# A depthwise-convolution mixer on eight cores: 64 channels of 8 images a core in place of 32 channels of 16

### What does this kernel compute?

```python
v = _gn(x)                                    # 32 groups of 4 channels, per image
x3 = _dwconv(v, w3, b3, 1)
x5 = _dwconv(v, w5, b5, 2)
x7 = _dwconv(v, w7, b7, 3)
x_cat = jnp.concatenate([x3, x5, x7], axis=1)
x_out = jnp.einsum('bchw,oc->bohw', x_cat, w_pw) + b_pw[None, :, None, None]
g = jnp.mean(x_out, axis=(2, 3))              # needs all 128 channels of the image
h = _mish(g @ w_a1.T + b_a1)
weights = jax.nn.softmax(h @ w_a2.T + b_a2, axis=1)
x_stack = jnp.stack([x3, x5, x7], axis=1)
out = x + jnp.einsum('bk,bkchw->bchw', weights, x_stack)
```

### What was edited?

A core takes 64 channels of 8 images. The gate's 128 channels of 8 images are 8 tiles of rows, not 16 (of which 4 are the core's own, as before). Two rows of the image belong to a slab instead of four being shared between 8-row blocks: a partition of the output now stands for a strip of two rows and one of 8 images. A channel is two matmuls of 192 columns (its lower and its upper slab), two channels share a PSUM bank (a pair), and there are 32 pairs. The banded matrices have 12 instead of 10 columns for each channel and image column, and there are 64 channels of them. The turned slabs are copied to `xT` as they come, so that the weight load of a channel reads it with a step of 16 elements; the reordering of the pixels is done when VectorE normalises. x is loaded once more, in the output's layout, to SBUF (`x_own`), GpSimd adds the mixed bias to it, the mix is added on chip, and `out` is only written. `shift` is as before, for the groups 2 and 3.

```diff
-NQ = 4
-BHALVES = CORES // NQ
-BC = B // BHALVES
-OC = C // NQ
-
-NBQ = P // OC
-NJ = BC // NBQ
+HALVES = 2
+IQ = CORES // HALVES
+BC = B // IQ
+OC = C // HALVES
+
+
+RC = P // BC
+NR = C // RC
+OWN = OC // RC
+NJ = 4
+NQ = NR // NJ
...
+PAIR = 2
+STRIPS = H // PAIR
+SLABS = STRIPS + 2
-BAND_SLOTS = [(-3, 1), (1, 1), (-1, 0), (1, 2), (-3, 2)]
-NS = PAIR * len(BAND_SLOTS)
+BAND_SLOTS = [(-3, 0), (-3, 1), (-3, 2), (1, 0), (1, 1), (1, 2)]
+ROLE = NK * PAIR
+NS = 2 * ROLE
+PAIRS = OC // 2
+PAIRS_IN_OCTET = OCTET // 2
+PAIRS_IN_GROUP = RC // 2
-EVICTED = 18
-UNITS = [(0, 4), (4, 4), (14, 4), (18, 4), (22, 2), (8, 6), (24, 4), (28, 2), (30, 2)]
+EVICTED = 16
+UNITS = [(0, 4), (4, 4), (8, 4), (12, 4), (16, 4), (20, 4), (24, 4), (28, 2), (30, 1), (31, 1)]
+EVICTED_UNITS = 4
+X_PIECES = ((0, 16), (16, 32))
-GROUPS = (((0, 0), (0, 1), (0, 2), (0, 3)), ((0, 4), (0, 5), (0, 6), (0, 7)), ((1, 0), (1, 1), (1, 2), (1, 3)),
-          ((1, 4), (1, 5), (1, 6), (1, 7)), ((0, 8), (1, 8)))
+GROUPS = (range(0, 4), range(4, 8), range(8, 12), range(12, 16), range(16, 18))
+ONCE = (range(0, 8, 2), range(8, 16, 2), range(16, 18, 2))
+SETS = (slice(0, 1), slice(1, 2), slice(2, 4), slice(4, 8))
+ACT_ROWS = (4, 5)
-SETS = ((slice(0, 1), slice(0, 1)), (slice(0, 1), slice(1, NJ)), (slice(1, 3), slice(0, NJ)), (slice(3, 4), slice(0, NJ)))
...
-        stage = sb("stage", [P, NQ, NJ, PIX])
-        xn = sb("xn", [P, XN_SLOTS, XN_LEN])
-        xT = sb("xT", [P, OC, 2, WINDOWS * BC])
-        y_own = sb("y_own", [P, 12, N0])
+        rows = sb("rows", [P, NR, PIX])
+        xn = sb("xn", [P, OWN, XN_LEN])
+        xT = sb("xT", [P, OWN, SLABS * BC, RC])
+        y_own = sb("y_own", [P, EVICTED, N0])
+        x_own = sb("x_own", [P, PAIRS, P])
+        mix = sb("mix", [P, EVICTED, P])
-        mix = stage[:, 0, :, :].rearrange("p j x -> p (j x)").rearrange("p (c x) -> p c x", x=P)
...
+        def conv_bank(pair):
+            return pair % CONV_BANKS + (CONV_BANKS * (pair // CONV_BANKS % 2) if pair >= EVICTED else 0)
...
+        def slabs_at(group):
+
+            return xT[:, group, :, :].rearrange("p (s b) c -> p s (b c)", b=BC)
...
+            src = ps[:, bank, 0:n * P].rearrange("p (n x) -> p n x", x=P)
+            copy(slabs_at(group)[:, slabs.start:slabs.stop:slabs.step, :], src).then_inc(done, 1)
...
+        def store(engine, u):
+
+            first, n = UNITS[u]
+            engine.dma_start(t["out"][:, first:first + n, :], x_own[:, first:first + n, :]).then_inc(stored, 16)
...
+            def load_rows(r):
+                if r in HALVED:
+                    sp.dma_start(rows[:, r, 0:PIX // 2], t["x_rows"][r, :, 0:PIX // 2]).then_inc(half_in, 16)
+                    sp.dma_start(rows[:, r, PIX // 2:PIX], t["x_rows"][r, :, PIX // 2:PIX]).then_inc(rows_in[r], 16)
...
+                    sp.dma_start(rows[:, r, :], t["x_rows"][r, :, :]).then_inc(rows_in[r], 16)
...
+            load_rows(0)
+            sp.dma_start(packs["pack_b"][:, :], t["pack_b"][:, :]).then_inc(pack_b_in, 16)
             load_bands(0)
+            load_rows(1)
+            load_rows(2)
+            load_rows(3)
+            load_bands(1)
+            load_rows(4)
+            load_rows(5)
+            load_rows(6)
+            load_rows(7)
+            load_bands(2)
+            sp.dma_start(packs["pack_g"][:, :], t["pack_g"][:, :]).then_inc(gate_in, 16)
+            load_bands(3)
+            load_x(0)
+            load_bands(4)
+            shift(2)
             load_x(1)
-            load_x(2)
-            load_bands(1)
-            load_x(3)
-            sp.dma_start(packs["pack_g"][:, :], t["pack_g"][:, :]).then_inc(gate_in, 16)
-            load_bands(2)
-            shift(2)
-            load_bands(3)
-            sp.wait_ge(feats_ready[1], FEATS)
-            sp.wait_ge(stat_ready[1], 1)
-            sp.wait_ge(rest_ready[1], 1)
-            sp.dma_start(x_kept[:, 0:KEPT_FROM, :], t["x_tiles"][:, 0:KEPT_FROM, :]).then_inc(x_kept_in, 16)
-            sp.dma_start(x_kept[:, KEPT_FROM:, :], t["x_tiles"][:, OC - KEPT_FROM:OC, :]).then_inc(x_kept_in, 16)
             shift(3)
-            sp.dma_start(t["out"][:, KEPT_FROM:OC - KEPT_FROM, :],
-                         t["x_tiles"][:, KEPT_FROM:OC - KEPT_FROM, :]).then_inc(out_filled, 16)
-            for n_done, u in enumerate(STORED_ORDER):
-                first, n = UNITS[u]
-                sp.wait_ge(x_added, n_done + 1)
-                sp.dma_start(t["out"][:, first:first + n, :], x_at(u)).then_inc(stored, 16)
-            sp.wait_ge(stored, 16 * len(STORED_ORDER))
-            sp.wait_ge(accumulated, 16 * len(DMA_ADDED))
+            load_bands(5)
+            load_bands(6)
+            load_bands(7)
+            for u in range(EVICTED_UNITS, len(UNITS)):
+                sp.wait_ge(mixed, u + 1)
+                store(sp, u)
+            sp.wait_ge(stored, 16 * len(UNITS))
...
+            def normalise(r, halves=((0, H),)):
+
+                dve.wait_ge(neg_mean_ready[set_of(r)], 1)
+                dve.wait_ge(scale_ready[set_of(r)], 1)
+                for top, bottom in halves:
+                    to = xn[:, r, PAD * W + top * W:PAD * W + bottom * W]
+                    nc.vector.tensor_scalar(to.rearrange("p (h w o) -> p h o w", o=OCT, w=OCT_W),
+                                            pixels[:, r, top:bottom, :].rearrange("p h (o w) -> p h o w", w=OCT_W),
+                                            neg_mean[:, r:r + 1], scale[:, r:r + 1], ALU.add, ALU.mult).then_inc(normed, 1)
...
+            def add_bias(u):
+
+                first, n = UNITS[u]
+                for piece, (begin, end) in enumerate(X_PIECES):
+                    if begin <= first < end:
+                        pool.wait_ge(x_in[piece], 16)
+                pool.wait_ge(bias_mixed, BMIX)
+                x = x_own[:, first:first + n, :].rearrange("p c (o x) -> p (c o) x", o=2)
+                nc.gpsimd.tensor_tensor(x, x, bmix[:, 2 * first:2 * (first + n)].unsqueeze(2).broadcast_to((P, 2 * n, SPX)),
+                                        ALU.add).then_inc(biased, 1)
+
+            def add_mix(u):
+
+                first, n = UNITS[u]
+                pool.wait_ge(biased, u + 1)
+                pool.wait_ge(mixed, u + 1)
+                x = x_own[:, first:first + n, :]
+                nc.gpsimd.tensor_tensor(x, x, mix[:, first:first + n, :], ALU.add).then_inc(x_added, 1)
...
+            for u in range(len(UNITS)):
+                add_bias(u)
+                if 0 < u <= EVICTED_UNITS:
+                    add_mix(u - 1)
...
+            for u, (first, n) in enumerate(UNITS):
+                if u < EVICTED_UNITS:
+                    dve.wait_ge(evicted, first + n)
+                    dve.wait_ge(weighed, u + 1)
+                else:
+                    dve.wait_ge(biased, u + 1)
+                    dve.wait_ge(conv_done, first + n)
+                    add_and_go_on(u, 0)
+                add_and_go_on(u, 1)
+                add_branch(u, 2).then_inc(mixed, 1)
...
+            for u in range(EVICTED_UNITS):
+                weigh(u)
+            for u in range(EVICTED_UNITS):
+                act.wait_ge(x_added, u + 1)
+                store(nc.scalar, u)
...
-            def between(c, n):
-
-                at = (c, n)
+            def between(pair, n):
+
+                at = (pair, n)
                 if at == (0, 3):
                     group_means(1)
                 if at == (1, 1):
...
                     turn(1, 1)
                 if at == (4, 0):
                     turn(1, 2)
-                if at == (4, 3):
+                if at == (4, 2):
                     turn(1, 3)
-                if at == (5, 3):
+                if at == (5, 0):
                     turn(1, 4)
-                if at == (7, 2):
+                if at == (5, 2):
+                    group_means(2)
+                if at == (6, 1):
+                    group_vars(2)
...
                     turn(2, 0)
                 if at == (8, 2):
                     turn(2, 1)
                 if at == (9, 0):
                     turn(2, 2)
+                if at == (10, 0):
+                    turn(3, 0)
                 if at == (10, 2):
-                    group_means(2)
+                    turn(3, 1)
+                if at == (11, 0):
+                    turn(3, 2)
                 if at == (11, 1):
-                    group_vars(2)
+                    group_means(3)
                 if at == (11, 3):
-                    turn(3, 0)
-                if at == (12, 3):
-                    turn(3, 1)
-                if at == (13, 2):
-                    turn(3, 2)
+                    group_vars(3)
                 if at == (12, 0):
                     hidden_weights()
-                if at == (12, 1):
-                    group_means(3)
-                if at == (13, 0):
-                    group_vars(3)
-                if at == (14, 1):
-                    gather_means(0)
-                if at == (15, 1):
```

(207 more changed lines are left out.)

842 lines of the change are left out of this document (284 added, 558 removed).

### Where does the old version spend its time?

The page is one execution under the profiler, slowest core; times in us unless marked ns, Lnnn a source line. Parts: engine busy times, 40 slices in busy tenths (PEclk is TensorE's granted clock), DMA queues, the critical chain, the costliest instruction groups (busy, mean ns, idle before and its releaser), DMA issues.

```text
span 73.7 us, 1341 instructions; the slowest of 8 cores (71.1 to 73.7 us)
## 1 busy us (share of the span) xinstructions
PE 60.0 (81%) x426; PEld 56.1 (76%) x426; DVE 49.7 (67%) x112; ACT 43.9 (60%) x114; POOL 36.4 (49%) x66
## 2 busy tenths in 40 slices
PE   4999949959899499979999999999999999920000
PEld 4999829949797499969797986899999999910000
DVE  2971259987705999986999693649888488992000
ACT  3983224764399949999958231367975999400000
POOL 7900033997499998899991980000000599220000
PEclk9999999999999999999999999999999999998555
DMA  0699999999999999999699968969540079999950
GB/s 8 222 266 252 296 309 299 310 345 378 291 300 336 363 261 347 367 296 358 227 232 164 205 212 208 206 273 253 87 120 16 0 74 136 148 225 193 217 125 21
DMA packets 7622, 16.48 MB, mean 224 GB/s; under 512 B 832, under 2 KB 3392, under 8 KB 7488
## 3 DMA queue, kind: packets, MB, share of 16 engines
q1 hardware_dynamic: 6608, 14.71, 68.6%
q0 software_dynamic: 864, 1.57, 14.3%
q10 hardware_dynamic: 144, 0.13, 0.6%
HBM read 13.20 MB, written 3.67 MB: 229 GB/s over the span
## 4 chain that ended last, share of the span: by engine, by line
DMA 25%; PE 21%; DVE 17%; SPq 15%; ACT 7%; issue 4%; DVEq 1%; ACTq 0%
DMA stage<-x_rows_dram 25%; PE ps L1247 18%; SPq L450 8%; ACT stage L554 7%; SPq L432 7%; DVE stage L1018 5%; DVE bn L800 3%; DVE bands L917 3%; DVE feats L857 2%; DVE sums L883 1%; DVE feats L866 1%; PE ps L1087 1%; PE ps L1090 1%; PE ps L1076 1%; DVE stage L1034 0%
## 5 line engine op out<-in xcount | busy, mean ns | idle before, releaser
L1247 PE MATMUL ps<-bands,xT 128*128 128x192 f32 (+1 forms) x256 | 41.1, 306 | 0.0
L1247 PEld LDWEIGHTS ps<-bands,xT 128*128 128x128 f32 x256 | 36.5, 189 | 0.5
L800 DVE BATCH_NORM_STATS2 bn<-stage 128x6 f32<-128x512 f32 x24 | 15.5, 682 | 4.2 <-DMA stage<-x_rows_dram 4.2
L789 POOL DMA_DIRECT2D out_dram<-stage x6 | 5.5, 1258 | 15.4 <-DMA out_dram<-x_tiles_dram 14.0
L1123 PE MATMUL ps<-pack_b_sb,xn 128*128 128x128 f32 x54 | 8.0, 275 | 2.9 <-DVE xn L842 1.4
L1123 PEld LDWEIGHTS ps<-pack_b_sb,xn 128*128 128x128 f32 x54 | 6.1, 140 | 4.0 <-issue 3.5
L417 ACT COPY xT<-ps 128x512 f32<-128x512 f32 (+2 forms) x12 | 6.0, 497 | 2.6 <-PE ps L1123 2.5
L1256 PE MATMUL ps<-ones_sb 128*128 128x128 f32 x36 | 6.7, 371 | 1.0 <-POOL ones_sb L646 1.0
L656 POOL TENSOR_TENSOR scale<-var_eps,minus_half 128x1 f32<-128x1 f32 (+3 forms) x4 | 4.2, 1060 | 6.2 <-DVE var_eps L831 6.1
L1256 PEld LDWEIGHTS ps<-ones_sb 128*128 128x128 f32 x36 | 6.5, 283 | 1.0 <-POOL ones_sb L646 1.0
L1018 DVE SCALAR_TENSOR_TENSOR stage<-ps,wt,stage 128x256 f32<-128x256 f32 (+1 forms) x10 | 5.9, 590 | 0.8 <-ACT stage L554 0.6
(11 more groups left out here) (98 smaller groups left out, 72.4 us busy)
## 6 DMA issues: line engine op xcount, KB each, us to landing
stage<-x_rows_dram SPq DMA_DIRECT2D x12, 512.0 KB, 14.4
out_dram<-x_tiles_dram SPq DMA_DIRECT2D x1, 1536.0 KB, 13.4
bands<-bands_dram SPq DMA_DIRECT2D x8, 140.0 KB, 10.1
stage<-x_rows_dram SPq DMA_DIRECT2D x4, 256.0 KB, 11.0
stage<-x_rows_dram SPq DMA_DIRECT2D x1, 1024.0 KB, 9.3
out_dram<-stage POOLq DMA_DIRECT2D x4, 256.0 KB, 7.0
bands<-bands_dram SPq DMA_DIRECT2D x8, 110.0 KB, 10.5
xT<-xT SPq DMA_DIRECT2D x2, 288.0 KB, 3.9
```

What stands on the lines that cost most here:

```text
L789: nc.gpsimd.dma_start(t["out"][:, first:first + n, :], mix[:, first:first + n, :], accum_op=ALU.add).then_inc(accumulated, 16)
L800: last = nc.vector.bn_stats(bn6[:, q, j, half, :], x_slot(q)[:, j, half * 512:half * 512 + 512])
L1247: ins = nc.tensor.matmul(pairs[:, :, places, :], xT[:, c, parity, m * BC:m * BC + P], rhs, start=(n == 0), stop=(n == 3))
```

### How long did it take before?

| what | value |
|---|---|
| time, median of 3 runs | 76.8 us (76.74 to 79.17) |
| the profiled execution: span from first to last instruction, slowest core | 73.7 us (cores: 71.1 to 73.7) |
| busy: TensorE matmul / weight load / VectorE / ScalarE / GpSimd | 60.0 / 56.1 / 49.7 / 43.9 / 36.4 us |
| DMA moved by that core | 16.48 MB, mean 224 GB/s |
| first and last convolution matmul (from the timeline) | 14.15 us and 64.98 us |
| gate weights ready (from the timeline) | 49.4 us |
| last arithmetic instruction ends | 66.85 us |

### What was expected?

TensorE was taken as the bound: start 13.7, convolution 42.7 and other work 11.9 put the last matmul near 68.3 us; 3.9 to the end gives a 72.2 us span, plus 3.1 makes 75.3 us, between 72.6 and 79.2.

### Faster or slower?

Slower: a run takes 24.4% more time than it did.

The changed kernel takes 95.84 us (median of 4 runs, 95.66 to 96.32), the kernel before in the same comparison 77.81 us; the ratio is 1.244 (95% interval 1.230 to 1.257): slower by 24%. The forecast was 75.3 us, at most 79.2. Ratios are taken from undisturbed runs alone and medians from all runs, which matters for one experiment, whose median of 87.65 us stands above its undisturbed runs (85.62 and 86.22 us).

The account below looks back on a forecast made before the run.

Parts of the forecast that it names:

- the term: TensorE's convolution: 256 records of 192 columns cost 42.7 us, 6.4 us more than the 36.3 us before.
- strongest way to slower: Convolution: strided weight loads no longer hide, or GpSimd's bias additions hold PSUM banks; 0.02 us a record, 5 us, 80 us.
- Mixing is no bound: Mixing after the gate: the gate is known sooner, near 44 us, so mixing does not limit the time.
- a way to hold back these banks: GpSimd's bias additions might delay the PSUM banks that pairs from 24 on wait for; no separate size given.
- 14.5 us of other work becomes 12: TensorE's convolution stretch: halved row work removes statistics matmuls and most waits for late tiles; 14.5 us becomes about 12.
- The start and the end: Convolution begins about 0.5 us sooner, at 13.7 us; last matmul to the end takes 3.9 us against 8.7.

### Why was the prediction wrong?

The prediction was 75.3 us, faster; the kernel takes 95.84 us, slower by 24%.

**The cost of a matmul was taken from another way of reading its weights. This is the main cause.** The prediction priced the convolution, 256 records of 192 columns, at 42.7 us, a little under the old 0.142 us a record scaled up by its columns. With weights read from neighbouring addresses that price is right: 0.167 us a record, 42.7 us. But the change reads one float32 in sixteen. A load then lasts 311 ns in place of 189, and it no longer hides: records are 0.222 us apart, 56.8 us for 256, 14.1 us over the term. With neighbouring weights and nothing else changed the ratio to the kernel before fell from 1.244 to 1.110, some 10 us; with GpSimd's additions shrunk in both, from 1.178 to 1.018, some 12 us. Put alone into the kernel before, this way of reading the weights raised its records from 0.142 to 0.221 us and its time from 77.22 to 90.18 us in one run. The prediction did name this as its strongest way to slower, but at 0.02 us a record, worth 5 us; it was 0.055 us, worth 14.

The Trainium skill, "SBUF — State Buffer", section "Door 1: The DMA port swizzle", says in its paragraph on cachelines that SBUF has 16-byte lines and that at least two hits on a line are needed for full bandwidth. The traces agree: with two elements a line (a step of 2) a load lasted 195 ns at the full clock, with one (a step of 4) 329 ns. The same paragraph puts the free stride for float32 at 4 elements; read as a step of 4 it differs from the measured 329 ns, and the measurement decides.

**"Mixing is no bound" failed.** The reason given was that the gate would be known sooner, near 44 us. It was not: the convolution went on behind the gate's last matmul at 58.45 us. An earlier gate would not have helped either, as TensorE's fixed order puts the gate ahead of pair 16 and pair 24 needs a PSUM bank that the mixing must have emptied: with neighbouring weights alone the gate's last matmul was done by 51.57 us, and the wait ahead of pair 24 grew from 3.31 to 6.71 us. What counts is how long the mixing takes beside the records of eight pairs. In the kernel before GpSimd did no arithmetic during the mixing. In the change it adds bias and mix to x at the same time, and VectorE's additions with both large inputs in SBUF took 1458 ns, not 751. The four units mixed first took VectorE 11.6 us in place of 5.9; the bias of the fifth unit, which comes behind three additions of mixes on GpSimd, was another 0.9 us late; TensorE stood for 3.3 us ahead of pair 24, and lost 1.6 us more behind that, where the clock was granted at 0.50 (1.0 us on the seven other cores, which had the same wait). With GpSimd's additions shrunk to two elements the ratio fell from 1.244 to 1.178 (5 us), and from 1.110 to 1.018 (7 us) where the weights were neighbours. The prediction had named GpSimd's bias additions as a way to hold back these banks, but put nothing for it into the sum. VectorE's additions from PSUM, beside the same GpSimd work, stayed at 751 ns.

That last difference is what the Trainium skill, "SBUF — State Buffer", section "Who interferes with whom", states: a VectorE instruction with two SBUF inputs contends with a GpSimd instruction that reads SBUF, one with at most one SBUF input, outside the 2-port performance modes, does not. The trace agrees, 1458 ns against 751 ns.

**"14.5 us of other work becomes 12" failed in size.** The prediction expected the halved row work to save some 2.5 us of statistics matmuls and waits between the first and the last matmul of the convolution. Between the first matmul at 15.33 us and the restart behind the gate at 58.45 us lie 130 records or 28.9 us of convolution, and 14.2 us of other work and waits: nothing was saved there. TensorE waited 3.6 us in three waits for ScalarE's copies to `xT`, which ScalarE's fixed order had put behind copies out of PSUM and sums of squares; the longest, 2.08 us, was followed by a stretch (38 to 47 us) at a mean clock of 0.62. With these copies moved ahead, on top of neighbouring weights and small additions, the time fell from 78.84 to 73.06 us, and what the same stretch holds beside its 130 records (21.7 us at 0.167 us each) fell from 16.8 to 9.5 us. The saving was there, and larger than forecast, but the order of ScalarE's program hid it.

**The start and the end.** The first convolution matmul came at 15.33 us, not at 13.7: it waited 1.33 us for the last copies. On the seven other cores of this execution it came between 13.37 and 14.93 us, so that part of this miss belongs to the one core. From the last matmul to the end of the span it took 3.2 us, forecast 3.9: writing the output once, with x on chip, does shorten the end, which was 8.7 us before.

Worked out, the miss in the span of 22.3 us (94.5 against 72.2) is 14.1 of convolution, 4.9 of the wait ahead of pair 24 and its clock, 2.3 of other work, 1.6 of the start, less 0.7 at the end: 22.2 us.

With the three costs taken away the new tiling runs at 0.944 of the kernel before (73.06 us). That this comes near the forecast does not prove the forecast's path, for that kernel cannot be used as it is: it leaves out nearly all of GpSimd's additions, and its weight loads read neighbouring addresses that hold other pixels. No run puts these additions on another engine or lays `xT` out so that the neighbours are the right pixels. That a correct kernel with this tiling would be faster is therefore not shown.

### What carries over to other kernels?

Before a matmul's duration is carried over, compare how it reads its stationary operand (the weights): a layout that makes the copies plain and the weight load strided moves the cost to the engine that can least bear it. Here it did not even make the copies cheaper: ScalarE's twelve copies to `xT`, of the same sizes, took 578 ns in the median in the kernel before, which sorted them by channel so that a load's weights are neighbours, and 579 ns in the changed one. A duration is also bound to what the neighbouring engines did at the time; price VectorE again when GpSimd gets arithmetic on SBUF beside it. Where one engine waits for another at a fixed place of its order, work saved ahead of that place only lengthens the wait. And when the pace of TensorE changes, look in every other engine's program order for work that now stands ahead of what TensorE waits for.

### What did the runs show of the hardware that was not expected?

- At the full granted clock the weight load of 128 float32 columns takes 189 ns with a step of 1, 195 ns with 2, 329 ns with 4 and 337 ns with 8 in one kernel (310 ns with 16 in the changed one): an edge between 2 and 4, not a slope.
- Slow loads set one spacing for matmuls of 128 and 192 columns alike, 0.221 us a record at the full clock.
- The granted clock changes a quick load much and a slow one little. Loads of neighbouring weights took 189 ns at a clock of 1.00 and 336 ns at 0.50, loads with a step of 16 took 310 ns and 332 ns. At 0.50 four records of 192 columns took 1.48 us with neighbouring weights and 1.49 us with the step, so that there the step cost next to nothing; at 1.00 a record took 0.167 us with neighbouring weights and 0.222 us with the step. The loads in question, first with neighbouring weights in the low clock and after it, then with the step of 16 in the low clock:

```profile
L1026 PEld LDWEIGHTS ps<-bands,xT x8: 287/336/336, 68.6 to 70.7; 128*128 128x128 f32 x8
...
L1026 PEld LDWEIGHTS ps<-bands,xT x38: 189/189/189, 72.8 to 78.9; 128*128 128x128 f32 x38
...
L1024 PEld LDWEIGHTS ps<-bands,xT x7: 332/332/333, 77.2 to 79.2; 128*128 128x128 f32 x7
```
